# A two-layer Swin block: attention products with v as weights, and the output turned back by VectorE

**Trace summary.** The page is one execution under the profiler, slowest core; times in us unless marked ns, Lnnn a source line. Parts: engine busy times, 40 slices in busy tenths (PEclk is TensorE's granted clock), DMA queues, the critical chain, the costliest instruction groups (busy, mean ns, idle before and its releaser), DMA issues.

```text
span 847.2 us, 35901 instructions; the slowest of 8 cores (842.6 to 847.2 us)
## 1 busy us (share of the span) xinstructions
PE 833.0 (98%) x13441; PEld 748.0 (88%) x13459; DVE 675.5 (80%) x2433; ACT 632.4 (75%) x1292; POOL 697.7 (82%) x804
## 2 busy tenths in 40 slices
PE   9999999999999999999999999999999999999988
PEld 5568899999999998999999999999999999988866
DVE  5648888888898887888888888898888888877752
ACT  3456777888877787887777788777787887777654
POOL 6467989898888988888888888888888888878851
PEclk9999999999999999999999999999999999999999
DMA  4101111111112111111111111111111111111000
GB/s 114 28 27 33 39 47 42 39 38 41 41 43 49 40 46 42 33 41 41 48 44 44 40 34 42 41 44 49 40 44 41 36 41 35 39 41 32 24 24 16
DMA packets 69762, 34.37 MB, mean 41 GB/s; under 512 B 55830, under 2 KB 69272, under 8 KB 69592
## 3 DMA queue, kind: packets, MB, share of 16 engines
q1 hardware_dynamic: 69592, 32.07, 15.2%
HBM read 6.36 MB, written 4.82 MB: 13 GB/s over the span
## 4 chain that ended last, share of the span: by engine, by line
PE 94%; issue 1%; DVE 1%; DMA 1%; SPq 1%; POOL 1%; ACT 0%; DVEq 0%; POOLq 0%
PE ps L491 21%; PE ps L678 15%; PE ps L611 12%; PE ps L574 9%; PE ps L508 7%; PE ps L511 6%; PE ps L509 6%; PE ps L551 6%; PE ps L642 5%; PE ps L486 4%; PE ps L690 2%; DMA kM<-kT 1%; SPq L392 1%; PE ps L448 0%; PE ps L428 0%
## 5 line engine op out<-in xcount | busy, mean ns | idle before, releaser
L1268 POOL TENSOR_TENSOR shifted<-shifted,negmax 113x392 f32<-113x392 f32 x256 | 211.3, 842 | 38.6 <-DVE negmax L1064 36.2
L835 ACT ACTIVATE probs<-shifted 113x392 f32<-113x392 f32 x256 | 129.2, 524 | 76.4 <-POOL shifted L1268 76.4
L843 ACT ACTIVATE probsT<-ps 98x392 f32<-98x392 f32 x256 | 123.1, 496 | 59.7 <-PE ps L491 59.4
L1053 DVE TENSOR_TENSOR shifted<-ps,table 113x392 f32<-113x392 f32 x256 | 134.6, 556 | 29.8 <-PE ps L574 29.8
L491 PE MATMUL ps<-ident,probs 113*98 113x113 f32 x1024 | 138.2, 262 | 1.3 <-DVE shifted L1053 1.3
L1064 DVE TENSOR_REDUCE negmax<-shifted 113x8 f32<-113x392 f32 x256 | 135.5, 550 | 1.1
L611 PEld LDWEIGHTS ps<-vM,probsT 98*49 98x49 f32 x4096 | 101.8, 125 | 20.0 <-issue 9.4
L491 PEld LDWEIGHTS ps<-ident,probs 113*98 113x98 f32 x1024 | 102.3, 127 | 17.3 <-issue 8.9
L611 PE MATMUL ps<-vM,probsT 98*49 98x18 f32 (+1 forms) x4096 | 112.1, 201 | 1.4 <-ACT probsT L843 1.4
L864 ACT ACTIVATE hid<-ps,bfc 128x392 f32<-128x392 f32 x192 | 104.1, 588 | 2.7 <-PE ps L511 1.3
L1260 POOL TENSOR_TENSOR hid_sq<-hid 128x392 f32<-128x392 f32 x96 | 78.0, 841 | 25.7 <-ACT hid L864 25.6
(11 more groups left out here) (111 smaller groups left out, 1912.3 us busy)
## 6 DMA issues: line engine op xcount, KB each, us to landing
kM<-kT SPq DMA_DIRECT2D x64, 85.8 KB
vM<-vA SPq DMA_DIRECT2D x128, 41.3 KB
vM<-vA SPq DMA_DIRECT2D x128, 38.3 KB
x_in<-in_x SPq DMA_DIRECT2D x32, 147.0 KB
kM<-kT SPq DMA_DIRECT2D x128, 36.8 KB
out_y<-y_out SPq DMA_DIRECT2D x32, 147.0 KB
tab<-in_tab SPq DMA_DIRECT2D x1, 392.0 KB, 4.5
par<-in_par SPq DMA_DIRECT2D x2, 152.5 KB, 6.0
```

Source lines behind the costliest of these rows:

```text
L835: act.activation(probs[:, buf, :], shifted[0:SP, buf, :], ACT.Exp).then_inc(s_ex[L], 1)
L843: act.activation(probsT[:, unit_buffer(L, u), :, :, :], free(ps[bank_of[f"T{L}{u}"]][0:PT, 0:1], (SP, 4), (64, 2), (1, TOK)), ACT.Copy).th ...
L1053: dve.tensor_tensor(shifted[0:SP, unit_buffer(L, u), :], ps[bank_of[f"sc{L}{u}"]][0:SP, 0:UNIT_COLS], table_of(x, L, u), ALU.add).then_inc ...
L1268: pool.tensor_tensor(s, s, free(negmax[:, buf, 0:1], (1, 8), (0, TOK)), ALU.add).then_inc(s_sh[L], 1)
```

**Old kernel.**

| | before |
|---|---|
| time, median of 2 runs | 848.7 us (848.55 to 848.86) |
| profiled execution | 848.99 us |
| its span, slowest core | 847.2 us (cores 842.6 to 847.2) |
| TensorE busy, matmuls | 833.0 us, 98% |
| VectorE busy | 675.5 us, 80% |
| ScalarE busy | 632.4 us, 75% |
| GpSimd busy | 697.7 us, 82% |
| chain that ended last | TensorE 94% |
| of it attention products (L611) | 12% |
| of it all turns by TensorE (L491) | 21% |
| granted clock of the cores | 0.998 to 1.0 |

**Reference program.**

```python
h = roll(ln1(x), (-3, -3))                      # then cut in windows of 49 tokens
q, k, v = split(h @ qkv_w + qkv_b)              # per head
attn = softmax(q * hd**-0.5 @ k.T + rel_bias + shift_mask)
o = attn @ v                                    # 49 x hd per window and head
x = x + roll(o @ proj_w + proj_b, (3, 3))
m = gelu(ln2(x) @ fc1_w + fc1_b)                # layer 0: m = ln3(m)
x = x + m @ fc2_w + fc2_b
```

**Patch.** In both layers v becomes the stationary operand of the attention products, and the turned probabilities are streamed (49 tokens). The output is feature by token, in four groups of 32 partitions: in layer 0 one head each (25 rows with the row sum), in layer 1 three heads each (27 rows). In layer 1 each group takes two accumulating matmuls, since v is spread over blocks that hold every second head. Layer 0 has 32 matmuls a strip in place of 16, layer 1 has 64 in place of 48. Layer 1's come in two calls, each behind three units of probabilities, where there was one call for each unit. VectorE then turns the output in blocks of 32 by 32 from PSUM, takes reciprocals, multiplies, and turns it back in blocks into the tile that the projection reads; in layer 1 the second part stands two stages later in its order. TensorE's turn of the output and ScalarE's copy are gone, and the projection's weights have 128 rows in the new order, with the bias at a row of ones.

```diff
@@ -43,6 +43,12 @@
 UNITS = (2, 6)
 QK = (112, C)
 VCOLS = tuple(n * (d + 1) for n, d in zip(NH, HD))
+GROUP = 32
+SLOTS = tuple(n // 4 for n in NH)
+GROUP_ROWS = tuple(n * (d + 1) for n, d in zip(SLOTS, HD))
+BLOCKS = -(-ST // GROUP)
+VBLOCK = VCOLS[1] // 2
+VBLOCKS = 4 * 2 * PAIRS + 2
 VARIANTS = (2, 4)
 QKVCOLS = tuple(2 * QK[L] + C for L in (0, 1))
 EPS = 1e-5
...
@@ -191,15 +202,16 @@
         kM = [sb(f"kM{L}", [QK[L], VARIANTS[L], ST]) for L in (0, 1)]
         vA = [sb(f"vA{L}", [PT, PAIRS, VCOLS[L]]) for L in (0, 1)]
 
-        vM = [sb(f"vM{L}", [PT, 8, 2, NH[L] // 2, HD[L] + 1]) for L in (0, 1)]
+        vM = [sb("vM0", [PT, 8, 2, NH[0] // 2, HD[0] + 1]), sb("vM1", [PT, VBLOCKS, VBLOCK])]
 
         negmax = sb("negmax", [SP, NUNIT, 8])
         shifted = sb("shifted", [128, NUNIT, UNIT_COLS])
         probs = sb("probs", [SP, NUNIT, UNIT_COLS])
         probsT = sb("probsT", [PT, NUNIT, 4, 2, TOK])
-        rden = [sb(f"rden{L}", [SP, PAIRS * NH[L]]) for L in (0, 1)]
-        o_norm = [sb(f"o_norm{L}", [SP, PAIRS, C]) for L in (0, 1)]
-        oT = [sb(f"oT{L}", [C + 1, ST]) for L in (0, 1)]
+        rden = [sb(f"rden{L}", [128, BLOCKS, SLOTS[L]]) for L in (0, 1)]
+        o_tokens = [sb(f"o_tokens{L}", [128, BLOCKS, GROUP]) for L in (0, 1)]
+        o_scaled = [sb(f"o_scaled{L}", [128, BLOCKS, GROUP]) for L in (0, 1)]
+        oT = [sb(f"oT{L}", [128, BLOCKS * GROUP]) for L in (0, 1)]
         hid = [sb(f"hid{L}", [128, HCH, ST]) for L in (0, 1)]
         hid_sq = sb("hid_sq", [128, HCH, ST])
         hid_ss = sb("hid_ss", [128, ST])
...
@@ -299,8 +312,7 @@
             over[f"q{L}"] = (s_qe[L], 1, 1)
             over[f"k{L}"] = (s_ke[L], 1, 1)
             over[f"v{L}"] = (s_ve[L], 1, 1)
-            over[f"o{L}"] = (s_on[L], 1, 1)
-            over[f"oT{L}"] = (s_oe[L], 1, 1)
+            over[f"o{L}"] = (s_o_tokens[L], 1, 1)
             over[f"pj{L}"] = (s_xo[L], 1, 1)
             over[f"f2_{L}"] = (s_fin[L], 1, 1)
             for c in range(HCH):
...
@@ -404,7 +416,11 @@
                 half = VCOLS[L] // 2
                 for h in (0, 1):
                     for r in (0, 1):
-                        sp.dma_start(free(vM[L][r * TOK:(r + 1) * TOK, h, r, 0, 0:1], (4 * half, PAIRS), (1, half)),
+                        if L == 0:
+                            home = free(vM[0][r * TOK:(r + 1) * TOK, h, r, 0, 0:1], (4 * half, PAIRS), (1, half))
+                        else:
+                            home = free(vM[1][r * TOK:(r + 1) * TOK, 4 * h + 2 + r, 0:1], (8 * half, PAIRS), (1, half))
+                        sp.dma_start(home,
                                      vA[L][h * TOK:(h + 1) * TOK, :, r * half:(r + 1) * half]).then_inc(s_vm[L], 16)
 
             def body(i):
...
@@ -590,40 +606,50 @@
                 mm.then_inc(s_pt[L], 1)
 
 
-            def attend(x, L, u):
+            def attend0(x):
                 if not x.exists(ns):
                     return
-                pe.wait_ge(s_pe[L], x.count(UNITS[L], u + 1))
-                if u == 0:
+                if x.first():
+                    pe.wait_ge(s_filler, 2)
+                pe.wait_ge(s_vm[0], x.count(64, 64))
+                if free_from := bank_free(x, "o0"):
+                    pe.wait_ge(*free_from)
+                pe.wait_ge(s_pe[0], x.count(UNITS[0], UNITS[0]))
+                g = ps[bank_of["o0"]]
+                for p in range(PAIRS):
+                    for h in (0, 1):
+                        t = p * PT + h * TOK
+                        for group in range(4):
+                            mm = pe.matmul(g[GROUP * group:GROUP * group + GROUP_ROWS[0], t:t + TOK], vM[0][:, 2 * p + h, group % 2, group // 2, :],
+                                           probsT[:, unit_buffer(0, group // 2), p, h, :], start=True, stop=True, skip_group_check=True)
+                mm.then_inc(s_pv[0], UNITS[0])
+
+
+
+            def attend1(x, half):
+                if not x.exists(ns):
+                    return
+                if half == 0:
                     if x.first():
                         pe.wait_ge(s_filler, 2)
-                    pe.wait_ge(s_vm[L], x.count(64, 64))
-                    if free_from := bank_free(x, f"o{L}"):
+                    pe.wait_ge(s_vm[1], x.count(64, 64))
+                    if free_from := bank_free(x, "o1"):
                         pe.wait_ge(*free_from)
-                first, pairs, head, heads = unit_place(L, u)
-                width = 2 * (HD[L] + 1)
-                g = ps[bank_of[f"o{L}"]]
-                for p in range(pairs):
-                    for n in range(heads // 2):
-                        i = head // 2 + n
-                        col = (first + p) * VCOLS[L] + i * width
-                        for h in (0, 1):
-                            mm = pe.matmul(g[HALF[h]:HALF[h] + TOK, col:col + width],
-                                           probsT[:, unit_buffer(L, u), p * heads // 2 + n, h, :],
-                                           vM[L][:, 2 * (first + p) + h, :, i, :], start=True, stop=True, skip_group_check=True)
-                mm.then_inc(s_pv[L], 1)
-
-
-            def o_turn(x, L):
-                if x.exists(ns):
-                    use = f"oT{L}"
-                    if free_from := bank_free(x, use):
-                        pe.wait_ge(*free_from)
-                    keep_warm(x, use)
-                    pe.wait_ge(s_on[L], x.count(1, 1))
-                    for p in range(PAIRS):
-                        mm = turn(ps[bank_of[use]][0:C, p * SP:(p + 1) * SP], o_norm[L][:, p, :], p == 0, p == PAIRS - 1)
-                    mm.then_inc(s_ot[L], 1)
+                pe.wait_ge(s_pe[1], x.count(UNITS[1], 3 * half + 3))
+                g = ps[bank_of["o1"]]
+                for p in range(2):
+                    pair = 2 * half + p
+                    for h in (0, 1):
+                        t = pair * PT + h * TOK
+                        for second in (0, 1):
+                            for group in range(4):
+                                j = 3 * (group // 2) + group % 2 + second
+                                block = 4 * (2 * pair + h) + ((2, 0), (3, 1))[group % 2][second]
+                                mm = pe.matmul(g[GROUP * group:GROUP * group + GROUP_ROWS[1], t:t + TOK],
+                                               free(vM[1][:, block, j:j + 1], (NH[1] // 2, GROUP_ROWS[1])),
+                                               probsT[:, unit_buffer(1, 3 * half + j // 2), 2 * p + j % 2, h, :],
+                                               start=second == 0, stop=second == 1, skip_group_check=True)
+                mm.then_inc(s_pv[1], 3)
 
 
             def project(x, L):
...
@@ -696,17 +721,13 @@
                 s0, s1, s2, s3, s4, s5 = Strip(i, 0), Strip(i, 1), Strip(i, 2), Strip(i, 3), Strip(i, 4), Strip(i, 5)
                 scores(s4, 1, (3, 4, 5), (0,))
                 scores(s4, 1, (3, 4, 5), (1,))
-                attend(s2, 0, 0)
-                attend(s2, 0, 1)
+                attend0(s2)
                 probs_turn(s4, 1, 0)
                 k(s1, 0)
                 q(s1, 0)
                 probs_turn(s4, 1, 1)
                 probs_turn(s4, 1, 2)
-                o_turn(s2, 0)
-                attend(s4, 1, 0)
-                attend(s4, 1, 1)
-                attend(s4, 1, 2)
+                attend1(s4, 0)
                 v(s1, 0)
                 probs_turn(s4, 1, 3)
                 project(s2, 0)
...
@@ -721,15 +742,12 @@
                 scores(s1, 0, (0, 1), range(PAIRS))
                 if s1.first():
                     last_products()
-                attend(s4, 1, 3)
-                attend(s4, 1, 4)
-                attend(s4, 1, 5)
+                attend1(s4, 1)
                 xT(s3, "A1")
                 fc1(s5, 1, 0)
                 fc1(s5, 1, 1)
                 v(s3, 1)
                 xT(s2, "M0")
-                o_turn(s4, 1)
                 k(s3, 1)
                 fc1(s5, 1, 2)
                 fc1(s2, 0, 0)
...
@@ -842,15 +861,6 @@
                         act.wait_ge(s_pv[L], x.back().count(UNITS[L], u + 1))
                     act.activation(probsT[:, unit_buffer(L, u), :, :, :],
                                    free(ps[bank_of[f"T{L}{u}"]][0:PT, 0:1], (SP, 4), (64, 2), (1, TOK)), ACT.Copy).then_inc(s_pe[L], 1)
-
-
-            def o_out(x, L):
-                if x.exists(ns):
-                    act.wait_ge(s_ot[L], x.count(1, 1))
-                    if x.back().exists(ns):
-                        act.wait_ge(s_pj[L], x.back().count(1, 1))
-                    act.activation(oT[L][0:C, :].rearrange("p (a h t) -> p a h t", a=PAIRS, h=2),
-                                   free(ps[bank_of[f"oT{L}"]][0:C, 0:1], (SP, PAIRS), (64, 2), (1, TOK)), ACT.Copy).then_inc(s_oe[L], 1)
 
 
             def gelu(x, L, c):
...
@@ -988,7 +996,8 @@
                 assert step[0] == NW
                 dve.wait_ge(s_w, NW)
                 for L in (0, 1):
```

(67 more changed lines are left out.)

**After the run.** Slower: a run takes 5.2% more time than it did.

The changed kernel takes 894.18 us (median of 9 runs, 891.87 to 896.14), against 850.59 us (median of 8) for the kernel before on the same chips. The ratio is 1.0522, with a 95% interval of 1.0503 to 1.0541: 5% slower, outside the predicted range of 818 to 886 us.

What follows compares the result with a forecast made beforehand. The prediction took TensorE to bound the kernel: 0.95 us saved, 0.35 us given back to the grouped wait and 0.4 to VectorE delays, net -0.2 us an iteration, times 32: -6 us, so 843 us, range 818 to 886.

Steps and rivals of the forecast that it cites:

- TensorE bounds the kernel: Whole kernel: TensorE is the limit, busy for 22.10 us of a 22.10 us iteration, VectorE for 18.87.
- The length of an iteration, 22.10 us: Kernel before: one iteration taken as 22.10 us, the base for the forecast's busy times.
- The products at 16 ns a record, 3.1 us: Attention products of both layers: 192 matmul records at an estimated 16 ns, 3.1 us, against 3.3 us for 128 before.
- loading 49 columns bounds the old products: Old attention products: loading 49 columns in each of two column tiles, not streaming, sets their 25 ns a record.
- The rival, 25 ns a record as a cost of each instruction: Attention products: each record costs 25 ns whatever columns it loads, so 1.5 us more; chance of slower by over 2%: 0.31.
- 0.95 was forecast: TensorE's saving an iteration: 0.2 us from the products plus 0.75 us from the two dropped turns of the output.
- The grouped wait of layer 1's first products: Layer 1's products wait for three evacuations together, which gives back about 0.35 us an iteration.
- VectorE gets two block transposes a layer ... 2.2 us less 0.1: VectorE in both layers: transposes of about 0.56 us each, less 0.1 for the narrower norm, making 21.0 of 22.1 us busy.
- 0.4 us of new TensorE waits on it: Each iteration: a nearly full VectorE delays row maxima and low parts, costing TensorE 0.4 us of waits.
- The strongest way to the other side: Attention products at a fixed 25 ns an instruction: net +1.5 us an iteration, about 890 us; slower by over 2%: 0.31.

**Why the prediction was wrong.**

The prediction was 843 us with a range of 818 to 886; measured were 894.18 us. The main cause is VectorE's added work of about 1.1 us a layer in each iteration: with VectorE's turn and norm of the output cut to about their old length in both layers, and all else as changed, the kernel took 848.85 us. It came out in two ways.

- In layer 0 the block transposes stand ahead of the row maxima of layer 1, and GpSimd's shifts, ScalarE's exponentials and TensorE's turns follow those maxima. With the holds below taken out, the kernel took 874.98 us; with layer 0's VectorE turn then also cut to its old length it took 848.79 us. So 26 us, or 24 by the median span of a core (867.4 to 843.6 us). The rest lies in the slowest cores: in the profiled execution the slowest had two iterations of 29.4 us, against 24.7, with TensorE's granted clock partly at the 1.2 GHz level. In the pair of runs GpSimd's waits for the maxima fell from 74.5 to 38.2 us, and TensorE's waits of 11.8 us for the strip that GpSimd norms behind its shifts went away. That the cost runs over the maxima is read from these waits. Moving layer 0's turn behind them gave 906.29 us, since VectorE's multiply was then held by GpSimd's shifts.
- In layer 1 the second transposes moved the statistics of the next strip about 1 us later, into a run of GpSimd instructions. A tensor_scalar of 4 columns there was held for about 3.1 us (11 times over 1.5 us on the profiled core, none before). With that sum made by a reduction, which isn't held, the kernel went from 894.18 to 874.98 us. So 19 us, the shorter holds of the same instruction in other iterations included. Layer 1's added VectorE time as such cost only about 3 us more, by cutting it too where layer 0's was already cut (848.79 to 845.44 us); cut alone it was not run.

Point by point:

- "TensorE bounds the kernel": right before, and it was the wrong thing to rest on after. The chain was 94% TensorE and became 40% VectorE.
- The length of an iteration, 22.10 us: wrong. The stretch taken for one iteration wasn't one. From one y_out to the next the kernel before took 24.39 us, with VectorE busy for 20.73. The estimate of 21.0 us busy in 22.1 (95%) would have been 22.8 in 24.4 (93%), so this slip alone didn't spoil the forecast.
- The products at 16 ns a record, 3.1 us: right in direction, and the saving was larger than forecast: 13 to 15.5 ns a record and 2.8 us. That loading 49 columns bounds the old products stays an inference from these numbers. The rival, 25 ns a record as a cost of each instruction, is refuted: 64 records took 0.84 us. The section "Instruction Overhead" of the page "TensorEngine Tiling (Array Packing)" of the Trainium skill gives each matmul an overhead of about 60 cycles on trn2. In this trace that can't be a charge on each record one after another, as four records together, one in each column tile, took 53 ns. TensorE's stages got about 1.2 us shorter an iteration, and its busy time in a whole one fell by 1.02 us (24.39 to 23.37, with VectorE's turn cut and the reduction), where 0.95 was forecast.
- The grouped wait of layer 1's first products, which need three evacuations of probabilities together, put at 0.35 us: right in kind, and half of what was measured. TensorE idles 0.68 us there, 23.5 us in all. The prediction's own rows gave that: the last evacuation ended at 414.78, and without the turn of the output, already booked as saved, the products could have started at 414.08, so 0.70 us. From the start of the turns of probabilities to the products the time grew by only 0.36 us (1.25 to 1.61), but in that figure the saved turn is already used up.
- "VectorE gets two block transposes a layer ... 2.2 us less 0.1": right. They take 0.60 and 0.61 us, and the new multiply 0.50, but for four instances of layer 1's that were held, up to 1.37 us.
- "0.4 us of new TensorE waits on it": this step failed. The amount was a guess for a full engine. It took no chain: it didn't ask which instructions behind the inserted work other engines wait for, nor what GpSimd does at the moment to which a small instruction moves. With VectorE's turn and norm cut to 32 of 416 columns in both layers the changed kernel took 848.85 us, so VectorE's work costs 45.3 us, or 1.4 us an iteration, over three times the guess. In the kernel before, VectorE's extra transposes alone, with TensorE as it was, gave 875.11 us.
- The strongest way to the other side named 890 us, near the measured time, but by another mechanism (a fixed cost of each matmul record), which the records refute. Its own sum, 1.5 us in each of 32 iterations, gives 897 us. That it came near was luck.

The saving on TensorE was mostly never seen. With VectorE's work as it is in the change, an iteration takes 25.2 us where it has no long hold, and the kernel before with extra transposes on VectorE takes 25.1. With that work cut and the holds gone the kernel took 845.44 us, 0.6% under the kernel before. TensorE is then busy 1.02 us less in an iteration, but idles 0.68 us at the grouped wait, and 0.34 us is left of it. A slower start and end take back about 3.5 us more of what that gives in the whole kernel.

**What to carry to other kernels.**

Work moved off the busiest engine is to be priced where it lands: look at what stands behind it in the new engine's order and who waits for that, not only at the engine's busy share. In this kernel 1.1 us in each iteration ahead of the row maxima cost 24 to 26 us, while the same work in layer 1's place cost 3, besides the 19 us of the small instruction that it moved. Before small VectorE instructions are shifted in time, look in the timeline at what GpSimd does there. Here a tensor_scalar was held through four GpSimd instructions and a multiply with two SBUF inputs through two, and a reduction that gives the same sum was not held. A wait made by grouping is to be counted from where the engine would arrive after the change, not from where it arrived before.

**What the runs showed of the hardware.**

- One VectorE tensor_scalar of 98x4 float32 took from 0.17 to 3.48 us, by what GpSimd ran beside it. In ten of its eleven longest instances it was held through four GpSimd instructions in a row, not only to the end of the one then running. In the later iterations the same instance came through behind the one then running (0.23 to 0.34 us, once 0.81), with the next following without a gap. What makes the difference isn't shown.
- A tensor_tensor with both inputs in SBUF was held as well (1.33 us against 0.50): 4 of 64 instances in the changed kernel, 30 of layer 0's 32 where it stood beside GpSimd's shifts. With one input in PSUM, none of 64 was.
- Small float32 matmuls with 25 to 27 weight columns in four column tiles took 13 to 15.5 ns a record, against 25 to 27 ns with 49 weight columns in two column tiles.
- A block transpose of 128x416 float32 took 0.60 us from PSUM and 0.61 us from SBUF on VectorE, and none of the 128 was held (longest 0.617 us).
- With the granted clock at 0.50 in part of them, two iterations took 29.4 us in place of 24.7; TensorE had been busy for 0.89 and 0.97 us of the 2 us before the clock fell.
